# A sparsemax attention and expert layer on one core: written orders for the first two steps, the seventh and the tail

**Trace summary.** The page is one execution under the profiler, slowest core; times in us unless marked ns, Lnnn a source line. Parts: engine busy times, 40 slices in busy tenths (PEclk is TensorE's granted clock), DMA queues, the critical chain, the costliest instruction groups (busy, mean ns, idle before and its releaser), DMA issues. The chain is left out here.

```text
span 805.3 us, 12777 instructions
## 1 busy us (share of the span) xinstructions
PE 602.6 (75%) x3776; PEld 353.8 (44%) x3781; DVE 622.2 (77%) x2537; ACT 370.0 (46%) x817; POOL 402.6 (50%) x555
## 2 busy tenths in 40 slices
PE   3473089539965998699869986998659975798785
PEld 1221034215434643464446435653446333555573
DVE  7399787996997799988997899699949997203332
ACT  3200036305742586258624862486316642675543
POOL 4110023421567555974597457845746257644333
PEclk9955559955999899999999998999979997899988
DMA  6230000120051013301230115001500020020120
GB/s 176 98 109 0 0 4 28 47 75 1 28 184 39 4 42 115 108 5 40 94 129 5 41 51 172 4 28 33 192 1 4 27 106 0 18 105 1 37 95 13
DMA packets 41626, 45.51 MB, mean 57 GB/s; under 512 B 4560, under 2 KB 39504, under 8 KB 39504
## 3 DMA queue, kind: packets, MB, share of 16 engines
q1 hardware_dynamic: 41552, 44.65, 16.9%
HBM read 23.14 MB, written 2.23 MB: 32 GB/s over the span
## 5 line engine op out<-in xcount | busy, mean ns | idle before, releaser
L881 DVE MAX8 top<-s_ps 128x8 f32<-128x64 f32 (+4 forms) x1920 | 311.9, 236 | 55.0 <-PE s_ps L608 52.8
L796 ACT ACTIVATE p_t<-t_ps 128x512 f32<-128x512 f32 x307 | 173.5, 598 | 73.0 <-PE t_ps L659 68.4
L606 PE MATMUL s_ps<-k_st,q_st 72*128 72x128 bf16 (+3 forms) x512 | 157.6, 338 | 32.4 <-DVE top L881 16.4
L517 POOL TENSOR_SCALAR_AFFINE_SELECT p_t<-p_t 128x512 f32<-128x512 f32 x128 | 95.4, 766 | 116.6 <-ACT p_t L796 116.6
L560 POOL TENSOR_TENSOR hid<-hid,gate 128x256 f32<-128x256 f32 x128 | 110.7, 865 | 46.3 <-DVE hid L1063 38.7
L546 POOL TENSOR_TENSOR hid<-silu,lin 128x256 f32<-128x256 f32 x108 | 100.7, 934 | 56.6 <-ACT lin L825 55.0
L659 PE MATMUL t_ps<-q_st,k_st 75*128 75x512 bf16 (+2 forms) x491 | 117.6, 317 | 10.8 <-ACT p_t L796 4.5
L608 PE MATMUL s_ps<-mask_q,ident 128*128 128x128 bf16 x512 | 118.3, 241 | 0.0
L672 PE MATMUL y_ps<-p_t,v_pad 128*32 128x512 f32 (+3 forms) x1024 | 93.2, 460 | 13.6 <-POOL p_t L517 13.6
L606 PEld LDWEIGHTS s_ps<-k_st,q_st 72*128 72x128 bf16 x512 | 52.7, 103 | 103.1 <-DVE top L881 69.8
L729 PE MATMUL t_ps<-hid,wd 128*128 128x256 f32 x180 | 61.9, 426 | 37.1 <-POOL hid L560 34.0
(11 more groups left out here) (146 smaller groups left out, 1018.4 us busy)
## 6 DMA issues: line engine op xcount, KB each, us to landing
gate<-gates_t SPq DMA_DIRECT2D x16, 1024.0 KB, 5.7
q_st<-parts SPq DMA_DIRECT2D x72, 128.0 KB
k_st<-parts SPq DMA_DIRECT2D x72, 128.0 KB
x_in<-in_L_attn_x SPq DMA_DIRECT2D x8, 256.0 KB, 3.1
x_res<-in_L_attn_x SPq DMA_DIRECT2D x8, 256.0 KB, 3.3
out<-f_summed SPq DMA_DIRECT2D x8, 256.0 KB, 2.2
wu<-in_L_ffn_w SPq DMA_DIRECT2D x1, 512.0 KB, 5.7
wv<-in_L_ffn_w SPq DMA_DIRECT2D x1, 512.0 KB, 6.6
```

The source lines that it names most:

```text
L517: last = nc.gpsimd.affine_select(out=on_diagonal, in_=on_diagonal, compare_op=ALU.is_ge, fill=0.0, base=0, pattern=[[0, 4], [1, P]], chann ...
L606: nc.tensor.matmul(bank[:, 0:w], q_st[p][0:KROWS, h * T + qt * P:h * T + qt * P + P], k_st[p][0:KROWS, h * T:h * T + w], start=True, stop= ...
L796: nc.scalar.activation(dst, src, ACT.Relu).then_inc(p_ready, 1)
L881: last = nc.vector.max(top[:, r, k, :], s_ps[(b.n * ROWSETS + r) % SBANKS][:, k:w:count])
```

**Timings so far.**

| what | value |
|---|---|
| median of 3 runs | 808.68 us (806.38 to 809.47) |
| time of the profiled execution | 807.25 us |
| its span | 805.3 us |
| TensorE matmul busy | 602.6 us (75%) |
| VectorE busy | 622.2 us (77%) |
| ScalarE busy | 370.0 us (46%) |
| GpSimd busy | 402.6 us (50%) |
| 1920 MAX8 of the scores on VectorE | 311.9 us |
| VectorE busy from 300 to 400 us (middle steps) | 92.46 us |
| VectorE busy from 100 to 200 us | 83.26 us |
| first scan of a sort, last scan of a sort, begin | 87.2 us, 669.6 us |
| mean granted TensorE clock | 0.89 of full |

**Reference program.**

```python
def sparsemax_lastdim(z):
    z_sorted = jnp.flip(jnp.sort(z, axis=-1), axis=-1)
    cs = jnp.cumsum(z_sorted, axis=-1)
    ...
    tau = (cs_k - 1.0) / k.astype(z.dtype)
    return jnp.maximum(z - tau, 0.0)
...
att = jnp.einsum('bhqd,bhkd->bhqk', q, k) * (1.0 / math.sqrt(hd))
att = jnp.where(causal[None, None], att, -jnp.inf)
att = sparsemax_lastdim(att)
y = jnp.einsum('bhqk,bhkd->bhqd', att, v)
...
x = _layernorm(x + attention(x))
x = _layernorm(x + experts(x))   # silu(x @ w1) * (x @ w3) @ w2, top 2 of 8, and a shared expert
```

**Modification.** The order of the first step, of the second and of the seventh, and of what follows the last sort, is written out for itself. STEPS has six entries now, two of their own and four that keep STEP, and the seventh step has gone into END. In HEAD the projections of batch 1 are spread among the scores of batch 0. No item is added or dropped. One wait of TensorE before an "up" now holds for the first two "up" of batches 6 and 7 too. "*3" is three times in a row, ":5" names the batch.

```diff
--- before.py
+++ after.py
@@ -66,9 +66,35 @@
 
 
 HEAD = """
-    project_x:0 project_qk:0*2 project_v:0 second_parts:0 load_stacks:0 scores:0*3 project_x:1
-    scores:0*2 project_qk:1 scores:0*2 project_qk:1 scores:0*2 project_v:1 scores:0*3 second_parts:1
-    scores:0*52 sort:0 load_stacks:1
+    project_x:0 project_qk:0*2 project_v:0 second_parts:0 load_stacks:0 project_x:1 scores:0*3
+    project_qk:1 scores:0*15 project_qk:1 scores:0*19 project_v:1 scores:0*4 second_parts:1 scores:0*17
+    load_stacks:1 scores:0*6 sort:0
+"""
+STEP_0 = """
+    count_short flags scores*3 fix turn_tau scores*7 pad_v scores*3 load_residual scores*3 transposed
+    scores*3 transposed scores transposed scores transposed scores*4 transposed*2 mask transposed scores
+    transposed times_v transposed scores project_x scores transposed mask scores project_qk transposed
+    scores*4 transposed*2 times_v scores mask transposed scores transposed*2 scores times_v transposed
+    scores mask scores*2 transposed scores project_qk times_v transposed scores transposed scores*2 mask
+    scores transposed*2 scores*2 transposed mask scores times_v transposed scores transposed scores
+    times_v scores transposed scores*2 transposed*2 project_v mask scores transposed bias_residual
+    scores mask scores transposed scores times_v scores*2 transposed*2 second_parts scores mask
+    transposed scores*2 times_v scores*2 transposed mask transposed scores times_v transposed*2 sort
+    transposed times_v mask transposed*2 mask times_v*2 copy_y load_stacks project_y
+"""
+STEP_1 = """
+    count_short residual flags scores*3 fix scores turn_tau scores*9 scale_x1 scores turn_x1
+    transposed*2 scores*8 transposed scores*2 project_x pad_v transposed logits scores transposed scores
+    mask scores transposed*2 route transposed times_v transposed route transposed softmax route mask
+    scores transposed route scores*2 transposed*2 mask route scores transposed scores route*2 scores
+    times_v scores*3 mask transposed times_v transposed scores transposed project_qk route scores
+    transposed scores route times_v scores transposed scores route transposed scores load_residual route
+    transposed mask transposed mask scores*2 route scores project_qk times_v route*2 scores*3 transposed
+    scores transposed scores transposed mask transposed scores*2 transposed scores times_v route
+    transposed scores bias_residual mask route project_v route scores transposed scores transposed
+    times_v scores*2 second_parts scores transposed scores mask route transposed times_v scores*2
+    transposed*2 scores transposed scores transposed*2 route times_v transposed turn_gates mask
+    transposed mask transposed mask sort times_v*2 load_stacks times_v copy_y project_y
 """
 STEP = """
     up*3 down*2 up*2 down*2 up down up*2 down up down up count_short down residual up flags down up
@@ -88,25 +114,42 @@
     project_y
 """
 END = """
-    up:5*3 down:5 up:5 down:5 up:5 down:5 up:5 down:5 up:5 down:5 up:5 down:5 residual:6 count_short:7
-    flags:7 up:5 down:5 fix:7 turn_tau:7 scale_x1:6 up:5 down:5 up:5 down:5 up:5 down:5 turn_x1:6 up:5
-    down:5 up:5 down:5 pad_v:7 load_residual:7 bias_residual:7 transposed:7 logits:6 route:6
-    transposed:7 route:6 softmax:6 route:6*2 up:5 down:5 transposed:7 route:6*4 transposed:7 mask:7
...
-    residual:7 up:6 down:6 up:6 down:6 scale_x1:7 turn_out:5 sum_out:5 up:6 down:6 up:6 down:6 up:6
-    down:6 turn_x1:7 scale_out:5 up:6 down:6 logits:7 up:6 down:6 route:7*2 softmax:7 route:7*5 up:6
-    down:6 route:7*6 up:6 down:6 route:7*6 up:6 down:6 turn_gates:7 up:6 down:6 up:6 down:6*3 copy_out:6
-    turn_out:6 up:7*2 sum_out:6 up:7 down:7 up:7 down:7 scale_out:6 up:7 down:7 up:7 down:7 up:7 down:7
-    up:7 down:7 up:7 down:7 up:7 down:7 up:7 down:7 up:7 down:7 up:7 down:7 up:7 down:7 up:7 down:7 up:7
-    down:7 up:7 down:7 up:7 down:7*3 copy_out:7 turn_out:7 sum_out:7 scale_out:7
+    up:4*2 down:4 up:4 down:4 up:4*2 down:4*2 up:4 down:4 up:4*2 down:4 up:4 down:4 count_short:6 up:4
+    residual:5 down:4 up:4 down:4 flags:6 scores:7 down:4 up:4 fix:6 scores:7 up:4 down:4 up:4 scores:7
+    down:4 scores:7 down:4 scores:7 up:4 scores:7 turn_tau:6 scores:7*2 down:4 scores:7 up:4 scores:7
+    up:4 scores:7 scale_x1:5 down:4 scores:7*3 up:4 scores:7*2 down:4 scores:7 turn_x1:5 down:4
+    scores:7*3 pad_v:6 scores:7 down:4 copy_out:4 transposed:6 scores:7 transposed:6 turn_out:4
+    transposed:6 logits:5 transposed:6*2 sum_out:4 scores:7 transposed:6 mask:6 scores:7 transposed:6*2
...
+    logits:6 route:6 down:5 route:6 softmax:6 route:6 transposed:7 load_residual:7 route:6*2
+    transposed:7 route:6 bias_residual:7 route:6*3 transposed:7 route:6 transposed:7 route:6*2 down:5
+    route:6*3 up:5 transposed:7 mask:7 transposed:7 down:5 up:5 transposed:7 up:5 transposed:7 down:5
+    route:6*2 mask:7 transposed:7 route:6 times_v:7 transposed:7*2 down:5 route:6 transposed:7
...
+    up:6 transposed:7 times_v:7 mask:7 transposed:7 up:6 transposed:7*3 times_v:7 down:6*2
+    transposed:7*3 mask:7 times_v:7 transposed:7 mask:7 times_v:7 transposed:7*2 down:6 mask:7 up:6
+    times_v:7*2 copy_y:7 up:6 project_y:7 down:6 residual:7 up:6 turn_out:5 up:6 scale_x1:7 sum_out:5
+    down:6 up:6 down:6*2 turn_x1:7 up:6 logits:7 up:6 down:6 route:7*2 up:6 softmax:7 route:7*7 down:6*2
+    route:7*3 up:6 route:7*3 down:6 up:6 route:7 scale_out:5 route:7*2 up:6 route:7 down:6 up:6 down:6
+    turn_gates:7 up:6 down:6 up:6 down:6 up:7 down:6*2 copy_out:6 turn_out:6 sum_out:6 up:7 down:7
+    up:7*2 down:7 up:7 down:7 up:7 down:7 up:7 down:7 up:7 down:7 up:7 scale_out:6 down:7 up:7 down:7
+    up:7 down:7 up:7 down:7 up:7 down:7 up:7 down:7 up:7 down:7 up:7 down:7 up:7 down:7 up:7 down:7*3
+    copy_out:7 turn_out:7 sum_out:7 scale_out:7
 """
-STEPS = (STEP, STEP, STEP, STEP, STEP, STEP, STEP)
+STEPS = (STEP_0, STEP_1, STEP, STEP, STEP, STEP)
 
 
 def schedule():
@@ -713,7 +756,7 @@
                     if b.n + 3 < B:
                         pe.wait_ge(pre_act, 8 * (b.n + 3) + 6)
 
-                if j > 1:
+                if j > 1 or b.n > TAIL:
                     pe.wait_ge(up_act, 2 * TILES * b.n + 2 * j - 2)
                 bank = banks_of_experts(b)[j % 2]
                 xs = x1_t[b.p][:, half * HALF:(half + 1) * HALF]

```

More of the change, by code:

```diff
@@ L90 @@
 END = """
-    up:5*3 down:5 up:5 down:5 up:5 down:5 up:5 down:5 up:5 down:5 up:5 down:5 residual:6 count_short:7
-    flags:7 up:5 down:5 fix:7 turn_tau:7 scale_x1:6 up:5 down:5 up:5 down:5 up:5 down:5 turn_x1:6 up:5
-    down:5 up:5 down:5 pad_v:7 load_residual:7 bias_residual:7 transposed:7 logits:6 route:6
-    transposed:7 route:6 softmax:6 route:6*2 up:5 down:5 transposed:7 route:6*4 transposed:7 mask:7
-    route:6*4 transposed:7 route:6*4 up:5 down:5 transposed:7 route:6*3 turn_gates:6 transposed:7*2
@@ L96 @@
[L96 to L100, removed]
@@ L101 @@
-    transposed:7 times_v:7 mask:7 transposed:7*2 mask:7 times_v:7*2 copy_y:7 project_y:7 up:6 down:6
-    residual:7 up:6 down:6 up:6 down:6 scale_x1:7 turn_out:5 sum_out:5 up:6 down:6 up:6 down:6 up:6
-    down:6 turn_x1:7 scale_out:5 up:6 down:6 logits:7 up:6 down:6 route:7*2 softmax:7 route:7*5 up:6
-    down:6 route:7*6 up:6 down:6 route:7*6 up:6 down:6 turn_gates:7 up:6 down:6 up:6 down:6*3 copy_out:6
-    turn_out:6 up:7*2 sum_out:6 up:7 down:7 up:7 down:7 scale_out:6 up:7 down:7 up:7 down:7 up:7 down:7
@@ new lines @@
+    up:4 scores:7 scale_x1:5 down:4 scores:7*3 up:4 scores:7*2 down:4 scores:7 turn_x1:5 down:4
+    scores:7*3 pad_v:6 scores:7 down:4 copy_out:4 transposed:6 scores:7 transposed:6 turn_out:4
+    transposed:6 logits:5 transposed:6*2 sum_out:4 scores:7 transposed:6 mask:6 scores:7 transposed:6*2
+    route:5 scores:7 scale_out:4 scores:7 transposed:6 scores:7*2 times_v:6 route:5 transposed:6 mask:6
+    scores:7*3 softmax:5 transposed:6 scores:7 transposed:6 scores:7 times_v:6 route:5 scores:7*2
@@ new lines @@
+    transposed:6 route:5*2 transposed:6 scores:7 transposed:6*2 route:5*2 transposed:6 scores:7 mask:6
+    scores:7 load_residual:6 route:5*2 scores:7 transposed:6 scores:7 times_v:6 route:5 transposed:6
+    mask:6 route:5 times_v:6 transposed:6 scores:7 mask:6 scores:7*2 times_v:6 mask:6 route:5 scores:7*3
+    transposed:6*3 scores:7*3 transposed:6*2 scores:7 mask:6 times_v:6 scores:7 bias_residual:6
+    transposed:6 route:5 transposed:6 route:5 scores:7 route:5 scores:7 transposed:6 scores:7 times_v:6
@@ new lines @@
+    scores:7 route:5 transposed:6*2 scores:7*2 transposed:6 route:5 transposed:6 mask:6 scores:7 route:5
+    transposed:6 mask:6 scores:7*3 times_v:6 scores:7*2 route:5 scores:7 transposed:6*3 turn_gates:5
+    mask:6 times_v:6 transposed:6*4 up:5 mask:6 sort:7 times_v:6*2 mask:6 times_v:6 copy_y:6 down:5
+    up:5*3 project_y:6 down:5*2 up:5*2 down:5 up:5 down:5 up:5 residual:6 down:5 count_short:7 up:5
```

(12 more changed lines are left out.)

**Forecast.** The prediction took VectorE as the limit in the steps (92.46 us busy of 100) and TensorE as nearly the limit in the tail. Its terms, 2 + 2 + 2 + 2 = 8 us less of 809, gave 801 us, range 788 to 812.

**After the run.** Change in run time: -1.1%.

The changed kernel took 797.73 us (median of 4 runs, 795.34 to 799.57), the kernel before 809.06 us (806.38 to 809.47). The ratio is 0.9891, with a 95% interval of 0.9859 to 0.9924: about 1.1% faster.

What follows compares the result with a forecast made beforehand.

Steps and rivals of the forecast that it cites:

- four terms: Savings claimed in the first step, the second step, the seventh step and the tail, 2 us each.
- The tail's term: After the last sort: finer interleaving and earlier "up" take half of "down"'s 9.0 us wait, less some given back: 2 us.
- TensorE is nearly its limit: In the 133 us tail: 94 us are the experts' matmuls alone, and attention beside them nearly fills TensorE.
- the 9.0 us in front of "down": In the tail: time that "down" waited, of which the change may take half.
- The first two steps' term: First and second step: three score tiles instead of one beside flags and mending save about 2 us in each.
- 2 us likewise: Second step: about 2 us saved, in the same way as in the first step.
- The seventh step's term: Seventh step: of VectorE's 11.5 us idle in two stretches of 10 us, 2 us are given back.
- the half clock of the first step: First step: TensorE's fall to half clock stays, since count_short still stands ahead of the next scores; no size given.
- The way to the other side: Seventh step and tail: batch 7's routing is fed later, its chain laid bare before the last experts; 816 us, slower 0.18.

**Why the prediction was right, and for the wrong reason.**

The forecast was 801 us (788 to 812) and faster; 797.7 us was measured. The sum was right by compensation: of its four terms, three gave nothing or the opposite, and the fourth was at least five times as large as said. That the time came out near the forecast was luck.

**The main cause.** The gain lies in the order behind the last sort. With that order alone and everything ahead of it as before, the kernel took 791.7 us, 0.9809 of the kernel before (0.9776 to 0.9842). TensorE sets the time there, and the old order made it stand before products of the other engines while work that depended on nothing open stood behind it in its queue. From batch 7's first transposed job to batch 7's y, TensorE does 256 matmuls in either order; in the old one it was idle for 6.1 us of 42.5 there, 3.4 of them at a single small matmul, the transposition of batch 6's gates, and then ran at half clock (0.50 from 700.6 to 706 us); with the new order it was idle for 0.3 us of 36.3. Two more traces with the old order there had the same gap (3.4 and 3.8 us) and 42.0 and 42.6 us; putting that one matmul some jobs further back in the old order made the stretch 37.3 us long. Next, batch 7's x1 was transposed 8.9 us behind y instead of 13.4 (each number the same in three traces), since three "up" and four "down" of batch 6's experts stood between instead of six of each. From the last scan to the end TensorE was idle for 19.0 us instead of 34.0, with 101.3 us busy instead of 101.7, and the tail took 120.3 us instead of 135.7. The new order up to the projection of batch 7 alone already gave 0.9824.

**The tail's term, "2 us", was mis-sized.** It measured 14.5 us in the two traces; by the timed runs the new order behind the last sort gave some 15 us alone, and some 11 us with the new seventh step. The direction was right, and so was the engine. The step that failed is "TensorE is nearly its limit": the 94 us of experts' matmuls in a tail of 133 us were compared with the whole, the rest was filled up in thought with attention, and the idle time on offer was taken from one row, the 9.0 us in front of "down". But TensorE was idle for 32.7 us of those 133.3 (100.6 busy), and 9.7 us of that (4.0, 3.4 and 2.3 us, all three gone in the kernel after) stood in front of single small matmuls, whose groups are far down in a list that is sorted by busy time, and half clock came with the gap of 3.4 us. In front of "down" 7.1 us stayed.

**The first two steps' term, "2 us each", had the wrong sign.** The new HEAD and first two steps alone took 811.35 us, 1.0091 of the kernel before (1.0053 to 1.0128). The argument was that three tiles of scores beside the mending of thresholds, instead of one, fill the gap. They do so in part: VectorE waits 0.5 us ahead of it instead of 1.5. But the thresholds became final at the same time (102.36 and 102.41 us), and the two tiles of scores were taken from behind the mending, where TensorE then stood 3.1 us instead of 1.1 in front of the thresholds' transposition, and VectorE 1.0 us behind them. Only the place of the items that were moved in was looked at, not the place that they left. In the whole first step VectorE waited 9.7 us for scores instead of 6.1 (9.1 us with the new first steps alone); what makes the rest of this wasn't tried. In the second step VectorE also waited 4.4 us for the softmax of the routing, since the new order took away the three tiles of scores that it had to do meanwhile. The prediction put the second step at "2 us likewise", without a look at its routing.

**The seventh step's term, "2 us", was nothing.** The new seventh step alone took 1.0005 of the kernel before (0.9974 to 1.0036). The idle windows there are the chain of flags and mending of two tiles, one after the other (TensorE's wait within the mending occurs twice, 3.5 us in all, before and after), and the new order didn't shorten it.

**What was right.** That the half clock of the first step would stay was right: TensorE's granted clock is 0.50 there in both traces, in the window from 89 to 110 us, after TensorE had waited 23.2 us for the first sort. The way to the other side that was named (batch 7's routing laid bare) didn't come about: batch 7's transposed x1 was ready 65.1 us after the last scan instead of 76.9.

**What stays open.** Moving the gates' transposition of batch 6 back, and that of batch 7's x1 forward, in the old order, gave 0.9971 (0.9941 to 1.0002), which times alone don't tell from no change: in its trace the first move gave some 5 us and the second 3 us, but 6.0 us were lost in batch 7's routing and gate load, behind which two pairs of experts had to go. So that single matmuls' waits are the whole of the gain isn't shown; that the order behind the last sort is its cause is. From the load of batch 7's gates to the last copy of the experts' sum the new tail took 30.1 us and the kernel before 33.0, but the same old order took 29.9 and 31.3 us in two other traces, at a granted clock of 1.00 and 0.95 instead of 0.90: these 2.9 us don't count as a gain of the order. Why the new first steps cost what they do is known in part only.

**What to carry to other kernels.**

Where several engines follow one written order, list for the engine that sets the time its single longest waits, however small the instruction behind each is, and ask what stands behind it that could run now; the idle time in front of the big group was here not the part that the order removed. An item that is moved fills one gap and opens another at the place that it left, on every engine that takes part in it: follow both. Try each part of a new order alone: here one part gave 1.9%, one gave nothing and one cost 0.9%.

**What the runs showed of the hardware that was not expected.**

The granted clock of a window and the durations of the matmuls in it can disagree. In the trace of the kernel with the new order behind the last sort up to project_y of batch 7 and everything ahead as before, the record gives full clock from 110 to 120 us, where all other traces have 0.50:

```profile
110.00:120.00 10.00, 9.09 (x41) 4.27 (x40) 8.44 (x54) 4.22 (x8) 0.64 (x1) 1.00 0.01 2
```

Yet the matmuls there took as long as at half clock (start, length):

```profile
112.21 0.63 PE L702 MATMUL t_ps<-q_st,k_st 75*128 75x512 bf16 x1
...
113.77 0.63 PE L649 MATMUL s_ps<-k_st,q_st 72*128 72x512 bf16 x1
```

The same two shapes in the kernel before, at a granted clock of 1.00:

```profile
135.33 0.38 PE L606 MATMUL s_ps<-k_st,q_st 72*128 72x512 bf16 x1
...
135.61 0.38 PE L659 MATMUL t_ps<-q_st,k_st 75*128 75x512 bf16 x1
```

The time didn't gain from the "full" clock either: from the first scan to the second it took 77.2 us, as in the kernel before. So the 0.944 of mean clock in that run, against 0.887 in three others, is a fault of the record, and a clock should be read together with a matmul's duration. The Trainium skill, "TensorE: Matmul & The Clock Gate", section "Seeing it yourself", warns of this: the clock gate's trace events "have been observed to be unreliable" on trn2. This run agrees, with 0.63 us at a stated 1.00 beside 0.38 us.

That each engine stood before its next item, even when a later one could run, fits what the same page of the Trainium skill states, section "Architectural detail: the array is 16× 32×32, not 1× 128×128": ScalarE and VectorE are strict first in, first out, and TensorE pulls only weight loads ahead. The traces agree: TensorE stood 3.4 us in front of the gates' transposition in the kernel before, and VectorE 4.4 us in front of the routing's third item in the kernel after, each with work behind it that depended on nothing open.
